# Logits of two heads from one stacked matmul, and values placed by transfers, in the cross-attention of layer 1

## The chip, the cores and the metric

The kernel runs on one core of a Trainium2 chip. Its metric is the device time of one execution in microseconds. A core has a matrix engine (TensorE, PE in the profile), a vector engine (VectorE, DVE), an activation engine (ScalarE, ACT), a general engine (GpSimd, POOL) and a queue that issues transfers (SyncE, SP). Each runs its own instruction list in order; they meet by semaphores. Transfers are carried out by 16 DMA engines that all queues share.

## What is computed

Input are 32 batches of 256 tokens with 256 features, and for each batch 77 context rows. Four blocks follow each other, each added to its input through a gate:

```python
x = x + jnp.tanh(g_xattn[0]) * _L0_xattn_ref(_layernorm(x), ctx, ctx, mask, ...)
x = x + jnp.tanh(g_ffn[0]) * _L0_ffn_ref(_layernorm(x), ...)
x = x + jnp.tanh(g_xattn[1]) * _L1_xattn_ref(_layernorm(x), ctx, Wq, Wkv, Wc)
x = x + jnp.tanh(g_ffn[1]) * _L1_ffn_ref(_layernorm(x), ...)
```

The change is in the third, with 16 heads of 16 features that share one set of keys and values:

```python
qp = jnp.einsum('bld,ed->ble', q, Wq)
idx = jnp.argmax(jnp.einsum('bld,bmd->blm', qp, kv), axis=-1)
mem = jnp.take_along_axis(kv, idx[..., None], axis=1)
mk, mv = jnp.split(jnp.einsum('bld,ed->ble', mem, Wkv), 2, axis=-1)
logits = jnp.einsum('bhld,bmd->bhlm', qh, mk) * scale
out = jnp.einsum('bhlm,bmd->bhld', jax.nn.softmax(logits), mv)
return jnp.einsum('bld,ed->ble', out, Wc)
```

Each of the 256 memory rows is one of the 77 context rows. So the kernel counts how often each context row is chosen, computes logits against the 77 rows, masks the rows with count zero, and weighs values and denominators by the counts. The fourth block is a mixture of 64 experts with top 8 routing and a shared expert.

## The kernel before

A loop over batches is software-pipelined. Pass n works on four batches: m = n + 1 (layer 0 attention), n (layer 0 feed-forward), c = n - 1 (layer 1 attention) and d = n - 2 (shared expert and routing). The order on each engine is written out by hand in `first(n)` and `second(n)`. After the loop the 64 experts run, with gathered rows.

Values in 32 bits are split into a high and a low half of 16 bits (`_h`, `_l`), and a product is a sum of three products of halves. For the layer 1 attention of batch c the order is:

- PE `c_qp` makes the queries in `ps_m`; ACT writes the high half `qp_h` (line 777) and DVE the low half `qp_l` (line 1551), feature-major: 128 rows are 8 heads of 16 features, in two column halves.
- PE `c_am`, DVE `c_argmax`, PE `c_cnt` give the counts of the context rows in `ps_tr`. DVE `c_counts` makes from them the mask row `mrow`, 4 copies of 77 columns (line 1575), and the weighted values `vc2` (line 1586).
- POOL `take_keys` makes `kb_h` and `kb_l` (lines 552, 553): the keys on 128 rows, 4 blocks of 77 columns, each block kept only on the rows of one head in each row half.
- PE `c_lg(r)`, r = 0 to 3 (128 tokens and 8 heads each), makes the logits in `ps_lg` with four products for each of two row halves of 64: mask, high-high, low-high, high-low (line 1111).
- DVE `c_max(r)` takes the maximum (line 1597), ACT `c_exp(r)` the exponential of each head (line 787), PE `c_pt` turns the probabilities (line 1126), ACT and DVE split them (lines 793, 1602), PE `c_av(r)` multiplies them by the values `vb` (line 1149), DVE `c_norm(r)` divides.
- 8 heads of 77 columns are 616 columns, turned in 5 blocks of 128. A block holds pieces of 2 or 3 heads, 12 pieces in all (`PARTS`), so the values must stand on 12 different row offsets. PE `c_vb` puts them there by 12 products with a shifted identity `wide` (line 1133), and ACT copies them to `vb` (line 797).

PE runs between these steps the layer 0 feed-forward: `b_l0` (line 1041), `b_l1` (line 1055), `b_l2` (line 1067), and the shared expert's down product `d_dn`. In `first(n)` PE's order around the logits is `b_l0(3)`, `c_cnt`, `d_dn(1)`, `c_lg(0)`, `c_vb`, `b_l1(0)`, `b_l1(1)`, `c_pt(0)`, `c_lg(1)`, `c_pt(1)`, `b_l1(2)`, transposes of batch m, `c_av(0)`, `c_lg(2)`, `c_pt(2)`, `c_pt(3)`, `d_cp`, `b_l1(3)`, `c_av(1)`, `c_lg(3)`.

SP issues the transfers of the loop: in pass n it stores the output of d (`store_x4`, line 398) and its rows for the experts (`store_rows`, line 394), then loads context (line 389) and tokens (line 385) of batch n + 2. POOL scatters token numbers into a table for the routing, 16 indirect transfers a batch (line 574).

## Time and profile before

| | |
|---|---|
| time, median of 3 runs | 1899.28 us (1893.28 to 1903.4) |
| time of the profiled execution | 1891.83 us |
| its span | 1890.1 us |
| instructions | 51981 |
| PE busy | 1683.4 us, 89% |
| DVE busy | 1320.1 us, 70% |
| ACT busy | 966.9 us, 51% |
| POOL busy | 1058.2 us, 56% |
| mean granted clock of TensorE | 0.969 |

The span covers the instructions of the one profiled execution; the time has a little around it. Busy times of PE overlap, since matmuls are pipelined and their ends are modelled: the distance between the starts of two matmuls tells more than the length of one. Line numbers are those of the kernel before. "Idle before <-" in a time line names what ended an engine's idle time.

### The profile page before, as it was taken

The page shows a single profiled execution, that of the slowest core. Times are in us where ns is not written, and L with a number is a line of the kernel's source. Part 1 is how long each engine was busy: PE and PEld are TensorE (multiplying, and loading weights), DVE is VectorE, ACT ScalarE, POOL GpSimd, SP SyncE. Part 2 cuts the span into 40 slices and gives each one's busy share as a digit, 9 for nine tenths or more (in the row PEclk, how much of TensorE's full clock was granted, in tenths as well). Part 3 has the DMA queues.
Part 4 walks back from the last instruction along what each step waited for, and adds up shares of the span by engine and source line. Part 5 has one row for each costly group of instructions (what it writes and reads, how often), then busy time and mean ns, then how long its engine had stood idle before and what let it go on. Part 6 is the DMA issues. An engine that isn't in the chain of part 4 may idle for free.

```text
span 1890.1 us, 51981 instructions
## 1 busy us (share of the span) xinstructions
PE 1683.4 (89%) x17309; PEld 1423.5 (75%) x17309; DVE 1320.1 (70%) x4615; ACT 966.9 (51%) x2803; POOL 1058.2 (56%) x1772
## 2 busy tenths in 40 slices
PE   3799999999899999999999999999999987367666
PEld 2588888888788888888888888888888875255554
DVE  4467777777677777777777777777777766245555
ACT  2355555555455555555555555555555554123332
POOL 2114555555455555555555555555555544669887
PEclk8899999999999999999999999999999998679999
DMA  4001100000000100000100000000000000158887
GB/s 130 9 9 22 21 20 20 20 20 20 20 20 20 20 20 18 21 20 20 18 17 19 20 20 20 20 20 20 20 20 20 18 14 14 47 139 203 200 200 158
DMA packets 97568, 80.15 MB, mean 42 GB/s; under 512 B 33835, under 2 KB 95224, under 8 KB 97528
## 3 DMA queue, kind: packets, MB, share of 16 engines
q1 hardware_dynamic: 68856, 60.46, 11.3%
q0 software_dynamic: 28672, 19.18, 5.7%
q8 instruction: 22, 0.36, 0.1%
q14 instruction: 18, 0.15, 0.0%
HBM read 51.63 MB, written 27.95 MB: 42 GB/s over the span
## 4 chain that ended last, share of the span: by engine, by line
PE 71%; issue 9%; ACT 6%; POOL 5%; DVE 5%; DMA 3%; POOLq 1%; SPq 0%; ACTq 0%; DVEq 0%
PE bank L1055 20%; PE bank L964 8%; PE bank L1041 6%; PE ps_yo L1067 6%; PE ps_m L964 4%; PE ps_lg L1111 4%; PE ps_yo L964 4%; ACT p L787 3%; PE ps_tr L986 3%; PE ps_lg L964 3%; PE ps_pt L1126 3%; PE ps_m L1149 2%; PE ps_pt L964 2%; PE ps_lg L1020 1%; POOL table L574 1%
## 5 line engine op out<-in xcount | busy, mean ns | idle before, releaser
L574 POOL DMA_INDIRECT table<-toki,slot x512 | 521.9, 1019 | 241.5 <-issue 205.6
L518 POOL TENSOR_TENSOR pool_pad<-pad_in 128x1 f32<-128x1 f32 x456 | 115.7, 254 | 368.4 <-PE ps_lg L1111 160.0
L787 ACT ACTIVATE p<-ps_lg,rmax 128x77 f32<-128x77 f32 x1024 | 234.8, 352 | 116.6 <-DVE rmax L1597 113.8
L1055 PE MATMUL bank<-h_h,wb 128*128 128x256 f16 x2048 | 266.1, 273 | 2.0 <-DVE h_l L1532 2.0
L1055 PE MATMUL bank<-h_l,wb 128*128 128x256 f16 x2048 | 266.2, 273 | 0.0
L1055 PEld LDWEIGHTS bank<-h_l,wb 128*128 128x128 f16 x2048 | 200.8, 98 | 23.6
L1055 PEld LDWEIGHTS bank<-h_h,wb 128*128 128x128 f16 x2048 | 193.6, 98 | 23.5 <-DVE h_l L1532 2.6
L1532 DVE SCALAR_TENSOR_TENSOR h_l<-bank,h_h 128x512 f16<-128x512 f32 x256 | 174.8, 683 | 17.1 <-ACT h_h L773 10.3
L590 POOL TENSOR_TENSOR rs<-nt,minushalf 128x2 f32<-128x2 f32 x128 | 92.5, 722 | 161.1 <-DVE nt L1501 158.5
L1597 DVE TENSOR_REDUCE rmax<-ps_lg 128x8 f32<-128x616 f32 x128 | 101.6, 794 | 84.5 <-PE ps_lg L1111 84.5
L773 ACT ACTIVATE h_h<-bank 128x512 f16<-128x512 f32 x128 | 77.1, 602 | 122.7 <-PE bank L1055 122.7
L793 ACT ACTIVATE pt_h<-ps_pt 128x384 f16<-128x384 f32 x128 | 62.7, 490 | 111.6 <-PE ps_pt L1126 111.6
L768 ACT ACTIVATE h_h<-bank 128x512 f16<-128x512 f32 x128 | 76.3, 597 | 80.5 <-PE bank L1041 79.1
L1510 DVE TENSOR_TENSOR xt_l<-ps_tr,xt_h 128x512 f16<-128x512 f32 x128 | 87.6, 685 | 41.9 <-ACT xt_h L731 41.8
L1602 DVE TENSOR_TENSOR pt_l<-ps_pt,pt_h 128x384 f16<-128x384 f32 x128 | 70.3, 549 | 65.5 <-ACT pt_h L793 65.3
L680 POOL DMA_INDIRECT out<-ey,aid x64 | 101.5, 1585 | 18.4 <-POOL pool_pad L518 8.5
L1041 PE MATMUL bank<-xt_h,wb 128*128 128x256 f16 x512 | 100.4, 279 | 9.3 <-DVE dn_l L1436 5.9
L1488 DVE BATCH_NORM_STATS2 stats<-x 128x6 f32<-128x256 f32 x256 | 96.0, 417 | 13.3 <-DMA x<-in_x 3.6
L731 ACT ACTIVATE xt_h<-ps_tr 128x512 f16<-128x512 f32 x128 | 76.6, 599 | 55.6 <-PE ps_tr L986 55.5
L1041 PE MATMUL bank<-xt_l,wb 128*128 128x256 f16 x512 | 100.3, 278 | 0.0
L964 PE MATMUL bank<-xt_h,gu_h 128*128 128x256 f16 x512 | 99.0, 275 | 0.0
L964 PE MATMUL bank<-xt_l,gu_h 128*128 128x256 f16 x512 | 98.9, 275 | 0.0
(287 smaller groups left out, 4598.3 us busy)
## 6 DMA issues: line engine op xcount, KB each, us to landing
ew<-in_egu_w SPq DMA_DIRECT2D x64, 256.0 KB
xrows<-xr SPq DMA_DIRECT2D x32, 320.0 KB, 2.3
x<-in_x SPq DMA_DIRECT2D x32, 256.0 KB
out<-x SPq DMA_DIRECT2D x32, 256.0 KB, 2.3
table<-toki,slot POOLq DMA_INDIRECT x512
ew<-in_edown_w SPq DMA_DIRECT2D x64, 128.0 KB
ctx<-in_ctxT SPq DMA_DIRECT2D x32, 77.0 KB, 1.9
stage_b<-in_k SPq DMA_DIRECT2D x1, 1024.0 KB, 8.6
```

The costliest lines, as they stand in the source:

```text
L518: return g.tensor_tensor(pool_pad[:, site:site + 1], pad_in[:, :], pad_in[:, :], ALU.mult)
L574: g.indirect_dma_start(out=table, out_offset=bass.IndirectOffsetOnAxis(ap=slot[:, t, k:k + 1], axis=0), in_=toki[:, t:t + 1], in_offset=No ...
L590: g.tensor_tensor(rs[i][:, :], nt[i][:, 0, :], minushalf[:, :], ALU.pow).then_inc(ln_root[i], 1)
L680: g.indirect_dma_start(out=out, out_offset=bass.IndirectOffsetOnAxis(ap=aid[u][:, 0:1], axis=0), in_=ey[u][:, :], in_offset=None, bounds_c ...
L787: ins = a.activation(p32[:, h * S2:(h + 1) * S2], ps_lg[:, h // HB, h % HB * S2:(h % HB + 1) * S2], ACT.Exp, bias=rmax[r % 2][:, h:h + 1])
L964: ins = mm(out_, s_, m_, start=(start and i == 0), stop=(stop and i == len(seq) - 1))
L1041: ins = mm(two(bank[j % 2])[:, m % 2, :], s_, m_, start=(k == 0), stop=(k == 3))
L1055: ins = mm(two(bank[j % 2])[:, m % 2, :], wb1[:, k, m * P:(m + 1) * P], hp[:, k, :], start=(i == 0 and k == 0), stop=(i == 1 and k == FK - 1))
L1067: ins = mm(two(ps_yo)[:, t, :], hp[:, k, t * P:(t + 1) * P], wb2[:, k, :], start=(i == 0 and k == 0), stop=(i == 1 and k == FK - 1))
L1488: last = v.bn_stats(stats[i][:, t, :], src[:, t, :])
L1532: v.scalar_tensor_tensor(hl[:, 2 * j:2 * j + 2, :], two(bank[j % 2]), 0.0, hh[:, 2 * j:2 * j + 2, :], ALU.max, ALU.subtract).then_inc(lo.s ...
L1597: v.tensor_reduce(rmax[r % 2][:, :].rearrange("p (g h) -> p g h", g=2), lg, AX, ALU.max, negate=True).then_inc(z_ok.sem, 1)
```

## The change

The queries of two neighbouring heads are stacked on 128 rows together with all that a logit needs. A tile `qs` has for each pair p of heads (32 rows of features) four bands of 32 rows: high, low, high, and a constant 65504. The key tile `kb` has two blocks of 77 columns, one for each head of the pair, and the bands high keys, high keys, low keys, and -65504 where the count is zero. One matmul of 128 rows and 154 columns then gives the logits of two heads with their mask, four of them those of 8 heads, in place of eight with 64 rows and 308 columns. The bands of `qs` are filled by 12 transfers from `qp_h` and `qp_l`, issued by SP. The values are put to their 12 row offsets by 12 transfers too, in place of PE's products and ACT's copy. `c_lg(0)` and `c_av(0)` wait for these transfers.

```diff
+            def stack_queries(b):
+                sp.wait_ge(qp_hi, b + 1)
+                w(sp, lg_rdy.sem, lg_rdy.nth(3, b - 1))
+                for at, half in ((0, qp_h), (2, qp_h), (1, qp_l)):
+                    if half is qp_l:
+                        sp.wait_ge(qp_lo, b + 1)
+                    for p in range(HB):
+                        sp.dma_start(qs[at * PR:(at + 1) * PR, p, :, :], half[p * PR:(p + 1) * PR, :, :]).then_inc(qs_in, 16)
+            def place_values(b):
+                sp.wait_ge(vc_ok, b + 1)
+                w(sp, av_rdy.sem, av_rdy.nth(3, b - 1))
+                for i, (k, h, at) in enumerate(PARTS):
+                    lo, hi = max(at, 0), min(at + S2, P)
+                    sp.dma_start(vb[lo:hi, i, :, :], vc2[lo - at:hi - at, :, :]).then_inc(vb_in, 16)
...
+            def body(n):
+                if on(n - 1):
+                    stack_queries(n - 1)
+                    place_values(n - 1)
+                if on(n - 2):
+                    store_x4(n - 2)
+                    store_rows(n - 2)
+                if on(n + 2):
+                    load_ctx(n + 2)
+                    load_x(n + 2)
+            sp.wait_ge(vb_clear, 1)
...
-                g.tensor_tensor(kb_h[:, :, :], kr_h[:, :].unsqueeze(1).to_broadcast([P, HB, S2]), hm, ALU.mult).then_inc(kb_ok, 1)
-                g.tensor_tensor(kb_l[:, :, :], kr_l[:, :].unsqueeze(1).to_broadcast([P, HB, S2]), hm, ALU.mult).then_inc(kb_ok, 1)
+                g.tensor_tensor(kb[0:2 * PR, :, :], kr_h[0:2 * PR, :].unsqueeze(1).to_broadcast([2 * PR, 2, S2]),
+                                pairmask[0:2 * PR, :].unsqueeze(2).to_broadcast([2 * PR, 2, S2]), ALU.mult).then_inc(kb_ok, 1)
...
             def c_qp(b):
                 act.wait_ge(qp_rdy, b + 1)
+                w(act, qs_in, 16 * 3 * HB * b)
...
-            def c_vb(b):
-                act.wait_ge(vb_rdy, b + 1)
-                a.activation(vb[:, :, :, :].rearrange("p s a n -> p (s a n)"), ps_tr[:, 0:len(PARTS) * 2 * VW], ACT.Copy).then_inc(vb_ok, 1)
...
-                    pe.wait_ge(kb_ok, 2 * b + 2)
+                    pe.wait_ge(kb_ok, b + 1)
                     pe.wait_ge(mrow_ok, b + 1)
+                    pe.wait_ge(qs_in, 16 * 3 * HB * (b + 1))
...
-                for i, (keys, queries) in enumerate([(mrow, None), (kb_h, qp_h), (kb_l, qp_h), (kb_h, qp_l)]):
-                    for g_ in range(2):
-                        rows = slice(g_ * 64, (g_ + 1) * 64)
-                        ins = mm(ps_lg[:, g_, 0:HB * S2], row0[rows, :] if queries is None else queries[rows, c, tt], keys[rows, :, :],
-                                 start=(i == 0), stop=(i == 3))
+                for p in range(HB):
+                    ins = mm(ps_lg[:, p // 2, p % 2 * 2 * S2:(p % 2 + 1) * 2 * S2], qs[:, p, c, tt], kb[:, :, :], start=True, stop=True)
...
-            def c_vb(b):
-                pe.wait_ge(vc_ok, b + 1)
-                for i, (k, h, at) in enumerate(PARTS):
-                    ins = mm(ps_tr[:, i * 2 * VW:(i + 1) * 2 * VW], wide[:, P - at:2 * P - at], vc2[:, :, :].rearrange("p a n -> p (a n)"),
-                             start=True, stop=True)
-                ins.then_inc(vb_rdy, 1)
...
                 if r == 0:
-                    pe.wait_ge(vb_ok, b + 1)
+                    pe.wait_ge(vb_in, 16 * len(PARTS) * (b + 1))
...
             def c_counts(b):
+                dve.wait_ge(handoff, b + 1)
+                w(dve, lg_rdy.sem, lg_rdy.nth(3, b - 1))
+                v.tensor_tensor(kb[2 * PR:3 * PR, :, :], kr_l[2 * PR:3 * PR, :].unsqueeze(1).to_broadcast([PR, 2, S2]),
+                                pairmask[2 * PR:3 * PR, :].unsqueeze(2).to_broadcast([PR, 2, S2]), ALU.mult)
                 dve.wait_ge(cnt_rdy, b + 1)
-                v.tensor_scalar(mrow[:, :, :], ps_tr[:, 2 * P:2 * P + S2].unsqueeze(1).to_broadcast([P, HB, S2]),
-                                0.0, NEG, ALU.is_equal, ALU.mult).then_inc(mrow_ok, 1)
+                v.tensor_scalar(kb[3 * PR:P, :, :], ps_tr[3 * PR:P, 2 * P:2 * P + S2].unsqueeze(1).to_broadcast([P - 3 * PR, 2, S2]),
+                                0.0, -BIG, ALU.is_equal, ALU.mult).then_inc(mrow_ok, 1)
                 cch.did(v.tensor_copy(cnt[:, :], ps_tr[0:S2, 3 * P:3 * P + 1]))
                 cch.wait()
-                w(dve, vb_rdy, b)
+                w(dve, vb_in, 16 * len(PARTS) * b)
...
+            v.memset(qs[3 * PR:P, :, :, :], BIG)
+            v.memset(vb[:, :, :, :], 0.0).then_inc(vb_clear, 1)
             dve.wait_ge(consts2, 26)
             body(-1)
```

Here HB = 4 is the number of head pairs, PR = 32 the rows of a pair, S2 = 77, P = 128. Besides, POOL no longer builds `wide` and `row0` before the loop, a wait on `vb_ok` in three places of PE becomes one on `vc_ok`, and the semaphore `tok_ok` is merged into `slots_ok`.

## Rows read from the trace of the kernel before

**Rows 1.** Windows: us, busy and (x) of PE, PEld, DVE, ACT, POOL; granted clock; DMA; GB/s.

```profile
700.00:1200.00 500.00, 489.51 (x5291) 418.24 (x5290) 383.32 (x1330) 288.84 (x837) 284.50 (x501) 1.00 0.08 19
```

**Rows 2.** Time line of SP's queue, 760:850: start, length, engine, line, operation.

```profile
771.47 0.40 SPq L398 DMA_DIRECT2D out<-x  x1
...
819.03 0.40 SPq L398 DMA_DIRECT2D out<-x  x1
```

**Rows 3.** Time line of PE, 815:830, around the first logits of a batch.

```profile
816.80 0.27 PE L964 MATMUL ps_yo<-dn_h,ac_l 128*128 128x256 f16 x1
817.00 0.30 PE L1111 MATMUL ps_lg<-mrow,row 64*128 64x308 bf16 x2
...
817.63 0.47 PE L1133 MATMUL ps_tr<-vc,wide 77*128 77x34 f16 x12
817.95 1.03 PE L1055 MATMUL bank<-h_h,wb 128*128 128x256 f16 x8
...
821.55 0.55 PE L1126 MATMUL ps_pt<-ident,p 128*128 128x128 f32 x3
...
829.33 0.30 PE L1111 MATMUL ps_lg<-mrow,row 64*128 64x308 bf16 x2
```

**Rows 4.** Time line of ACT, 810:830: high queries, exponentials of logits 0 and 2.

```profile
811.24 0.60 ACT L777 ACTIVATE qp_h<-ps_m 128x512 f16<-128x512 f32 x1 [0.41 <-PE ps_m L964]
...
819.66 1.83 ACT L787 ACTIVATE p<-ps_lg,rmax 128x77 f32<-128x77 f32 x8 [3.46 <-DVE rmax L1597]
...
827.44 1.83 ACT L787 ACTIVATE p<-ps_lg,rmax 128x77 f32<-128x77 f32 x8
```

**Rows 5.** Time line of DVE, before the loop and 811:819.

```profile
17.29 0.75 DVE L1472 TENSOR_SCALAR wb<-wb,sg 128x2048 f16<-128x2048 f16 x1
...
811.87 0.69 DVE L1551 SCALAR_TENSOR_TENSOR qp_l<-ps_m,qp_h 128x512 f16<-128x512 f32 x1 [0.31 <-ACT qp_h L777]
...
817.96 0.88 DVE L1697 SCALAR_TENSOR_TENSOR x<-ps_yo,sgc,x 128x256 f32<-128x256 f32 x2
818.75 0.79 DVE L1597 TENSOR_REDUCE rmax<-ps_lg 128x8 f32<-128x616 f32 x1
```

**Rows 6.** Time line of SP's queue where transfers are issued back to back.

```profile
2.33 0.47 SPq L376 DMA_DIRECT2D stage<-in_wk  x1
2.84 0.47 SPq L376 DMA_DIRECT2D stage<-in_wv  x1
...
7.73 0.43 SPq L409 DMA_DIRECT2D bqk<-in_bk  x1
8.21 0.43 SPq L410 DMA_DIRECT2D mT<-in_maskT  x1
...
1668.95 0.37 SPq L449 DMA_DIRECT2D ew<-in_egu_w  x1
1669.36 0.47 SPq L450 DMA_DIRECT2D ew<-in_edown_w  x1
```

**Rows 7.** DMA issues: tiles, queue, operation, count, KB each, median us to landing.

```profile
xrows<-xr SPq DMA_DIRECT2D x32, 320.0 KB, 2.3
...
ctx<-in_ctxT SPq DMA_DIRECT2D x32, 77.0 KB, 1.9
```

**Rows 8.** Time line of PE at three places; in brackets idle time before and releaser.

```profile
93.83 1.87 PE L1055 MATMUL bank<-h_h,wb 128*128 128x256 f16 x8 [0.22 <-DVE h_l L1532]
95.49 1.78 PE L1055 MATMUL bank<-h_l,wb 128*128 128x256 f16 x8
97.11 1.04 PE L1055 MATMUL bank<-h_h,wb 128*128 128x256 f16 x8
...
1526.12 0.63 PE L986 MATMUL ps_tr<-ident,xn 128*128 128x128 f32 x4 [2.40 <-ACT xn L726]
...
1565.87 1.05 PE L1067 MATMUL ps_yo<-wb,h_h 128*128 128x256 f16 x8 [1.42 <-DVE h_l L1532]
```

**Rows 9.** Windows of PE alone: us, busy (x), granted clock, DMA share, GB/s.

```profile
1528.00:1529.00 1.00, 1.00 (x7) 0.50 0.02 1
```

More of the change, by code:

```diff
@@ L34 @@
 HS = 1.0 / 32
-NEG = -1e30
+BIG = 65504.0
+PR = 2 * DH
 XD = 4
@@ L130, in build @@
         before16 = sb("before16", [P, P], F16)
-        row0 = sb("row0", [P, P], BF16)
         iota_k = sb("iota_k", [P, S2])
-        wide = sb("wide", [S2, 3 * P], F16)
         ebase = sb("ebase", [P, E])
         headmask = sb("headmask", [P, HC])
-        halfmask = sb("halfmask", [P, HB])
+        pairmask = sb("pairmask", [P, 2])
         pad_in = sb("pad_in", [P, 1])
@@ L202, in build @@
         kr_h, kr_l = sb("kr_h", [P, S2], F16), sb("kr_l", [P, S2], F16)
-        kb_h, kb_l = sb("kb_h", [P, HB, S2], F16), sb("kb_l", [P, HB, S2], F16)
+        kb = sb("kb", [P, 2, S2], F16)
+        qs = sb("qs", [P, HB, C2, S], F16)
         vpc = sb("vpc", [S2, DH])
@@ L272, in build @@
         bools_ok = sem("bools_ok")
+        vb_clear = sem("vb_clear")
         small_dma = sem("small_dma")
@@ L426, in _ @@
             load_split(8)
-            load_ctx(1)
-            load_x(1)
-            load_ctx(2)
-            load_x(2)
-            load_ctx(3)
-            load_x(3)
-            store_x4(0)
-            store_rows(0)
-            load_ctx(4)
-            load_x(4)
-            with sp.Fori(3, NB - 2) as n:
-                store_x4(n - 2)
-                store_rows(n - 2)
-                load_ctx(n + 2)
-                load_x(n + 2)
-            for b in range(NB - 4, NB - 1):
-                store_x4(b)
-                store_rows(b)
+            def body(n):
[9 more added lines that the diff above has]
+            sp.wait_ge(vb_clear, 1)
+            for n in range(-1, 3):
+                body(n)
+            with sp.Fori(3, NB - 2) as n:
+                body(n)
+            for n in range(NB - 2, NB + 1):
+                body(n)
             store_rows(NB - 1)
@@ L470, in _ @@
             g.memset(before16[:, :], 1.0).then_inc(consts2, 1)
-            g.memset(row0[:, :], 0.0).then_inc(consts2, 1)
             g.memset(headmask[:, :], 1.0).then_inc(consts2, 1)
-            g.memset(wide[:, :], 0.0).then_inc(consts2, 1)
-            pool.wait_ge(consts2, 5)
+            pool.wait_ge(consts2, 3)
             g.affine_select(out=ident[:, :], in_=ident[:, :], compare_op=ALU.not_equal, fill=1.0,
@@ L479, in _ @@
                             base=0, pattern=[[1, P]], channel_multiplier=-1).then_inc(consts2, 1)
-            g.affine_select(out=row0[:, :], in_=row0[:, :], compare_op=ALU.not_equal, fill=1.0,
-                            base=0, pattern=[[0, P]], channel_multiplier=1).then_inc(consts2, 1)
             g.affine_select(out=headmask[:, :], in_=headmask[:, :], compare_op=ALU.is_ge, fill=0.0,
                             base=0, pattern=[[-DH, HC]], channel_multiplier=1).then_inc(consts2, 1)
-            g.affine_select(out=wide[:, :], in_=wide[:, :], compare_op=ALU.not_equal, fill=1.0,
-                            base=P, pattern=[[-1, 3 * P]], channel_multiplier=1).then_inc(consts2, 1)
-            pool.wait_ge(consts2, 10)
+            pool.wait_ge(consts2, 6)
             g.affine_select(out=headmask[:, :], in_=headmask[:, :], compare_op=ALU.is_gt, fill=0.0,
                             base=DH, pattern=[[DH, HC]], channel_multiplier=-1).then_inc(consts2, 1)
-            g.affine_select(out=row0[:, :], in_=row0[:, :], compare_op=ALU.not_equal, fill=1.0,
-                            base=-P // 2, pattern=[[0, P]], channel_multiplier=1).then_inc(consts2, 1)
-            pool.wait_ge(consts2, 12)
-            g.tensor_tensor(halfmask[:, :], headmask[:, 0:HB], headmask[:, HB:HC], ALU.add).then_inc(consts2, 1)
+            pool.wait_ge(consts2, 7)
+            g.tensor_tensor(headmask[:, 0:HB], headmask[:, 0:HB], headmask[:, HB:HC], ALU.add).then_inc(consts2, 1)
+            pool.wait_ge(consts2, 8)
+            g.tensor_tensor(pairmask[:, :], headmask[:, 0:2], headmask[:, 2:HB], ALU.add).then_inc(consts2, 1)
             g.iota(iota_k[:, :], pattern=[[1, S2]], base=0, channel_multiplier=0,
@@ L513, in _ @@
             g.memset(pool_pad[:, :], 0.0).then_inc(consts2, 1)
-            pool.wait_ge(consts2, 30)
+            pool.wait_ge(consts2, 26)
             def plain(site):
@@ L973, in transposes @@
                     else:
-                        w(pe, vb_ok, b - 1)
+                        w(pe, vc_ok, b - 1)
                 elif i == 1:
@@ L1198, in d_cp @@
                 elif isinstance(b, int) and b + 3 >= NB:
-                    pe.wait_ge(vb_ok, b + 2)
+                    pe.wait_ge(vc_ok, b + 2)
                 else:
@@ L1335, in last_batch @@
                 d_dn(1, b)
-            pe.wait_ge(consts2, 30)
+            pe.wait_ge(consts2, 26)
             pe.wait_ge(setup_lo, 5)
```

22 lines of the change are left out of this document (8 added, 14 removed).

## Prediction

> **What bounds the kernel now.** I read the stretches first: from 700 to 1200 us PE is busy for 489.51 of 500 us at a granted clock of 1.00, the other engines far less [rows 1]. So PE sets the pace of the loop over batches; what PE does not have to do is gained, and what PE has to wait for is lost, unless a wait that is there already takes it up. The same transfer comes 47.56 us later in the next batch (771.47, 819.03) [rows 2], and 32 batches of 47.56 us are 1522 of the 1890.1 us.
>
> Then PE in order of time around the first logits of a batch [rows 3]. The shared down product ends near 816.91 (last start 816.80, and 0.11 of stream), the eight logit matmuls start at 817.00, the twelve that place the values at 817.63, the dense product at 817.95, the first transposes of probabilities at 821.55. The reader is to see that eight matmuls of 308 columns fill only about 0.53 us, because the two row halves run side by side, but that the step from 816.91 to 817.63 is 0.72: about 0.09 on either side is lost where PE goes over to 64 rows and back. Last, what the logits wait for: ACT writes the high queries from 811.24 to 811.84 [rows 4]. They are used at 817.00, 5.16 us later.
>
> **The change part by part, for one batch.**
>
> *Logits on PE.* Removed: 4 times 8 matmuls, each time a step of 0.72. Added: 4 times 4 matmuls of 128 rows and 154 columns. No row has 154 columns. A 256-column matmul costs 0.109 us of stream ((1.03 - 0.27) / 7), a 34-column one 0.027 ((817.95 - 817.63) / 12) [rows 3]; between them 154 columns come to about 0.07, four to 0.28. The step falls by 0.44.
>
> *Values.* Twelve matmuls go, 817.63 to 817.95, 0.32 us. ACT's copy of them (not on the path) goes too.
>
> *What of this reaches the end.* First stretch: from the start of logits 0 to the first transposes is 4.55 us now (817.00 to 821.55). With the new logits and no values it is 0.28 + 3.48 for the dense product (32 matmuls of 0.109) = 3.76. The 0.12 us in which PE waited for the exponentials (ACT from 819.66 for 1.83, to 821.49) [rows 4] goes, as logits (0.5 with the pipe), maximum (0.79) [rows 5], exponentials (1.83) and three hand-overs need about 3.3 us, less than 3.76. Gain 0.79. Second: logits 1 give 0.40. Third: logits 2 give nothing. Logits 3 start at 829.33 [rows 3] right behind the exponentials of logits 2 (827.44 + 1.83 = 829.27) [rows 4]; those follow a chain on DVE that runs without a hole since the maximum of logits 1, so what PE saves it waits for. Fourth: logits 3 give 0.37. Sum 1.56 us a batch. Bounds: 1.15 if PE still loses the 0.09 on both sides, 2.0 if logits 2 count as well.
>
> *Queries put to their rows.* Added on SP: twelve transfers of 32 rows, eight behind the high queries, four behind the low ones, which DVE has written by 812.56 [rows 5], before the ninth is issued. Logits 0 wait for all twelve, and PE is an in-order queue: the dense product, its DVE and ACT work and every later batch stand behind that wait. SP wakes 0.19 after what it waits for (x4 ends on DVE at 817.96 + 0.88 = 818.84 [rows 5], the store is issued at 819.03 [rows 2]). A queue of fixed small issues goes at 0.475 each (7.73 to 8.21); a pair in the last stage at 0.41 (1668.95 to 1669.36), the first weights at 0.51 (2.33 to 2.84) [rows 6]. A landing takes 1.9 (ctx, into SBUF) to 2.3 (xrows, 320 KB) from the issue [rows 7]. No row goes from SBUF to SBUF: I bound it by 1.4 (estimate: ctx less about 0.5, as no HBM read stands in it) and 2.3, and take 1.9, the nearest row. So: 811.84 + 0.19 + 11 x 0.475 + 1.9 + 0.05 = 819.2, against 817.00. PE waits 2.2 us. Ends: 0.41 and 1.4 give 818.0, a wait of 1.0; 0.51 and 2.3 give 820.0, a wait of 3.0. The queue is free at 811.84 (its last transfer is x, issued in the batch before), so nothing comes on top.
>
> The Trainium skill (DMA: Bandwidth & Descriptors, "Issuing engines are not separate DMA queues") says that the sequencer's time to initiate a DMA is usually small beside the DMA itself. By that rule the queries would be there by 814, before 817.00, and the sum would be that of rival C; this trace speaks against it, with an issue time of 0.475 eleven times over against a landing of 1.9.
>
> *Values put to their rows.* Twelve more transfers, behind the first twelve on SP and behind the values (ready at about 817.2). They issue from 817.7 and land at 817.7 + 5.2 + 1.9 = 824.8. The first product with values comes 6.8 us after the start of logits 0, at 826.0. Hidden, by 1.2 us; they show only from an issue of about 0.56 us on, since twelve of them then outlast 6.8 us.
>
> *Others queued behind on SP.* The store of x4, now issued at 819.03, goes behind both groups to about 823.5; its buffer is written again a batch later. The store of rows waits for the routing that DVE makes later anyway. Context and x loads come after both. All free.
>
> *DVE and POOL.* POOL makes one small key tile in place of two, 1 us less and not on the path. DVE gets one small multiply (0.2 to 0.3) and its mask tile is half as wide (about 0.15 less): both before PE needs them now that PE waits for queries until 819.2. At no wait they would matter by 0.1. The new waits (ACT and DVE for the transfers of the batch before) were met 30 us earlier. The merged semaphore of token and slot costs nothing.
>
> *Before the loop.* DVE clears the stacked queries and the value tile while PE waits for DVE: 0.75 for 2048 elements of 16 bits [rows 5], so about 1 us, at most 2.5, once.
>
> *TensorE's clock.* The stall of 2.2 us is itself a risk. In this trace an idle time of 2.40 before 1526.12 was followed by a granted clock of 0.50 (1.2 of 2.4 GHz) at 1528, an idle time of 1.42 before 1565.87 by none [rows 8, 9]. What a loss costs: in batch 0, 16 matmuls took 97.11 - 93.83 = 3.28 us in place of 1.75, so 1.5 to 1.6 us [rows 8]. The last gap ahead of that one was only 0.22, so what stands around a gap counts too. My stall is nearer to 2.40 than to 1.42; bounds are no batch and every batch. I take a little over half of them, 0.55 x 1.6 = 0.9 us a batch.
>
> *Sum.* 2.2 - 1.56 + 0.9 = +1.54 us a batch, x 32 = 49 us, with the clear 50. Against the profiled execution's own time of 1891.8 us that is 1942; the median of the runs shown lies 7.4 us above it, and the same 50 on 1899.3 gives 1949.
>
> **The rivals.**
>
> A. *Stall, no clock loss.* 2.2 - 1.56 = +0.64, x 32 = 21 us: 1920. For it: PE is dense on both sides of the stall. The Trainium skill (TensorE: Matmul & The Clock Gate, "Why this matters for your kernels") warns only of idle gaps longer than mine. Against it: the 2.40 above.
>
> B. *The transfers are quick* (the faster side). Place: the last query transfer against 817.00 + 1.56. It decides at an issue and landing that end before 818.56. With 0.41 and 1.4 the wait is 1.0, too short to cost the clock by the 1.42 row: 1.0 - 1.56 = -0.5 a batch, -17 us: 1882. For it: no HBM stands in these transfers. Against it: even so it takes both lower ends at once.
>
> C. *No stall at all*: the twelve issues overlap, and the last query lands before 817.00. Then logits 0 start as before, but their maximum stands behind x4 on DVE and starts at 818.75 as now [rows 5], so the exponentials end at 821.49 and the first transposes start at 821.55. The 0.79 of the first stretch is not gained; 0.77 is left: -25 us, 1874. Against it: the issue rows.
>
> D. *Slow transfers.* An issue of 0.51 or more, 2.3 to land, the wait 3.0 and the clock lost in nearly every batch (+1.4): 3.0 - 1.56 + 1.4 = +2.8, x 32 = 91 us: 1990. With an issue of 0.6 the values come late as well. For it: there are many more transfers than the traced loop has, and no row shows twelve in a burst inside it.
>
> E. *The change doesn't do what it says*: the transfers coincide with something that makes PE wait anyway, within 9 us of now.
>
> **How the numbers follow.** Forecast 36%, A 20%, D 17%, B 14%, C 6%, E 7%. The likeliest is 1949, its own range (0 to all batches with the clock lost, 1.15 to 2.0 saved) 1910 to 1975. For 8 in 10 the range must take in most of B and D: 1888 to 1990. A measurement of this kernel can tell about 0.5%, 9.5 us, from no change. Faster by more than that (below 1890): C and most of B, 15%. Within: E, the rest of B and the low edge of A, 16%. Slower: 69%.
>
> **What would show it.** SP: 24 new issues a batch, the first at 0.2 us behind the high queries, 0.41 to 0.51 apart. PE: a wait of about 2.2 us before the first logits, its releaser the query transfers, none before the first product with values; logit groups of four with 0.07 between them. Granted clock below 1.00 in some slices of the loop. The period of a batch 49.1 against 47.56. If the wait is under 1.5 us, or the clock stays at 1.00, the forecast's size is wrong; if PE waits for values, the order on SP was mis-costed.

## The result, and the profile after

| | before | after |
|---|---|---|
| time, median of 10 runs each on one chip | 1893.7 us | 2047.24 us |
| ratio, 95% interval | | 1.0806 [1.0786, 1.0827] |
| span of the profiled execution | 1890.1 us | 2046.4 us |
| mean granted clock | 0.969 | 0.936 |
| usual distance of two batches | 47.6 us | 51.9 us |

The changed kernel is 8.1% slower: 153.5 us, or 4.80 us for each of the 32 batches. The prediction had said 1949 us, +1.54 a batch, and its range ended at 1990.

The windows of the changed kernel first (columns as in [rows 1]). The second line is one us inside the dense product behind the first logits.

```profile
700.00:1200.00 500.00, 448.14 (x4592) 385.44 (x4591) 352.34 (x1211) 259.54 (x759) 249.16 (x450) 0.96 0.12 25
...
846.00:847.00 1.00, 1.00 (x7) 0.69 (x6) 0.92 (x7) 1.00 (x5) 0.82 (x1) 0.50 0.07 7
```

PE was busy for 489.51 of the 500 us before; now 448.14, and at a granted clock of 0.96 where it was 1.00. So PE still sets the pace, but it stands for about a tenth of the time, and part of its work runs at a granted clock of 0.50, which is 1.2 GHz. No other engine took its place: all are less busy than before. The waits of PE name what it stands for (columns: engine, tile and line, what ended the wait; us in total, times, longest).

```profile
PE ps_lg L1116 <- DMA qs<-qp_l: 122.7, 32, 6.4
...
PE ps_m L1145 <- DMA vb<-vc: 26.4, 23, 4.2
```

The queries are late in all 32 batches, by 3.8 us in the mean; the values in 23. Next SP's queue, the counterpart of [rows 2], through one batch:

```profile
835.31 4.99 SPq L401 DMA_DIRECT2D qs<-qp_h  x8
840.35 2.50 SPq L401 DMA_DIRECT2D qs<-qp_l  x4
842.95 9.45 SPq L409 DMA_DIRECT2D vb<-vc  x12
852.69 0.42 SPq L418 DMA_DIRECT2D out<-x  x1
```

Eight issues take 4.99 us and four 2.50, which is 0.63 each; the twelve of the values take 9.45, 0.79 each. The 24 hold the queue for 17 us. The line views of the two source lines give the duration of one issue (min/median/max in ns):

```profile
L401 SPq DMA_DIRECT2D qs<-qp_l x128: 575/591/601, 96.2 to 1738.7; - x128
...
L409 SPq DMA_DIRECT2D vb<-vc x384: 622/751/1689, 98.7 to 1748.0; - x192
```

The time lines of ACT (high queries), DVE (ahead of layer 0's last low half) and PE of the same batch; compare [rows 3, 4]. It is one of the longer batches, 52.7 us to the next one.

```profile
834.58 0.60 ACT L789 ACTIVATE qp_h<-ps_m 128x512 f16<-128x512 f32 x1 [0.63 <-PE ps_m L971]
```

```profile
839.35 0.33 DVE L1571 TENSOR_TENSOR kb<-kr_l,pairmask 32x154 f16<-32x154 f16 x1
839.69 0.32 DVE L1574 TENSOR_SCALAR kb<-ps_tr 32x154 f16<-32x154 f32 x1
```

```profile
840.13 0.27 PE L971 MATMUL ps_yo<-dn_h,ac_l 128*128 128x256 f16 x1
844.33 0.69 PE L1116 MATMUL ps_lg<-kb,qs 128*128 128x154 f16 x4 [3.93 <-DMA qs<-qp_l]
844.82 1.91 PE L1062 MATMUL bank<-h_h,wb 128*128 128x256 f16 x8
846.53 1.92 PE L1062 MATMUL bank<-h_l,wb 128*128 128x256 f16 x8
848.23 1.88 PE L1062 MATMUL bank<-h_h,wb 128*128 128x256 f16 x8
849.94 1.04 PE L1062 MATMUL bank<-h_l,wb 128*128 128x256 f16 x8
850.82 0.49 PE L1130 MATMUL ps_pt<-ident,p 128*128 128x128 f32 x3
851.15 0.43 PE L1116 MATMUL ps_lg<-kb,qs 128*128 128x154 f16 x4
851.41 0.38 PE L1130 MATMUL ps_yo<-ident,p 128*128 128x128 f32 x2
```

PE is through with the shared down product at 840.24 (840.13 and 0.11 of stream) and starts the logits at 844.33: 4.09 us of stall, in the place where the prediction had 2.2. Then the matmuls have twice their length for some 5 us: eight of them take 1.71 from start to start (844.82 to 846.53) where they took 0.87 before. The second logits show the price of four matmuls at the full clock: 0.26 from start to start (851.15 to 851.41), which the prediction took as 0.28.

### The profile page after: what moved, and what is told of

It reads as the page before. It is cut to its first block, busy times and chain, and to the rows that moved or that the text cites. A ratio compares the mean times of both kernels' runs of the same rounds, so it can differ in the third digit from the quotient of the medians.

```text
span 2046.4 us, 51100 instructions
## 1 busy us (share of the span) xinstructions
PE 1683.1 (82%) x16413; PEld 1434.1 (70%) x16413; DVE 1339.7 (65%) x4649; ACT 953.6 (47%) x2771; POOL 1025.8 (50%) x1736
## 4 chain that ended last, share of the span: by engine, by line
PE 46%; SPq 19%; issue 13%; ACT 6%; POOL 5%; DMA 5%; DVE 5%; POOLq 1%; another core or an unknown queue 0%; ACTq 0%; DVEq 0%
PE bank L1062 13%; SPq L401 10%; SPq L409 8%; PE bank L971 7%; PE ps_yo L1074 5%; PE ps_m L971 4%; PE ps_lg L971 3%; ACT p L799 3%; PE ps_tr L993 2%; POOL table L585 2%; DMA vb<-vc 2%; PE ps_m L1145 2%; PE bank L1048 2%; PE ps_pt L1130 2%; PE ps_pt L971 2%
## 5 line engine op out<-in xcount | busy, mean ns | idle before, releaser
L585 POOL DMA_INDIRECT table<-toki,slot x512 | 516.1, 1008 | 254.9 <-issue 212.8
L1062 PE MATMUL bank<-h_h,wb 128*128 128x256 f16 x2048 | 301.1, 296 | 1.8 <-DVE h_l L1527 1.8
L1062 PE MATMUL bank<-h_l,wb 128*128 128x256 f16 x2048 | 289.9, 289 | 0.0
L1062 PEld LDWEIGHTS bank<-h_h,wb 128*128 128x128 f16 x2048 | 212.5, 106 | 37.7 <-DVE h_l L1527 2.3
L1062 PEld LDWEIGHTS bank<-h_l,wb 128*128 128x128 f16 x2048 | 213.4, 104 | 36.2
L1116 PE MATMUL ps_lg<-kb,qs 128*128 128x154 f16 x512 | 61.5, 248 | 126.0 <-DMA qs<-qp_l 122.7
L1116 PEld LDWEIGHTS ps_lg<-kb,qs 128*128 128x128 f16 x512 | 37.7, 103 | 138.8 <-DMA qs<-qp_l 112.1
```

The lines of the kernel that those rows point to most:

```text
L585: g.indirect_dma_start(out=table, out_offset=bass.IndirectOffsetOnAxis(ap=slot[:, t, k:k + 1], axis=0), in_=toki[:, t:t + 1], in_offset=No ...
L1062: ins = mm(two(bank[j % 2])[:, m % 2, :], wb1[:, k, m * P:(m + 1) * P], hp[:, k, :], start=(i == 0 and k == 0), stop=(i == 1 and k == FK - 1))
```

## The experiments

Every time stands beside runs of the kernel before on the same chip, and ratios are against those. "Usual batch" is the distance of two batches, from first logits to first logits, that recurs most often in the profiled execution. It is near the lower end: in the kernel before 21 of 30 distances are within 0.1 us of 47.6, in the changed kernel only 10 within 0.1 of 51.9, and the others are mostly longer. The means are 48.1 and 52.9.

**1. Queries only.** The changed kernel, with the values put to their rows by PE and ACT again.

```diff
-                    place_values(n - 1)
...
+            def c_vb(b):
+
+                pe.wait_ge(vc_ok, b + 1)
...
```

> The changed kernel with the values put to their rows by PE and ACT again, so that only the queries go by transfers. Theory 1 (SP's issue of the twelve query transfers, 0.63 us each, and their landing hold the first logits, and PE's clock falls after that wait): the wait of about 4 us before the first logits stays, so 2030 to 2045 us; the two sets of transfers overlap and the second costs almost nothing alone. Theory 2 (the cost is shared between the two sets in proportion to their transfers): about half of the loss goes, 1970 us.

Measured: 2050.75 us, ratio 1.0753 [1.0668, 1.0837]; inside the first expectation by the ratio (2036 us where the kernel before takes 1893.7); usual batch 51.9 us, the same as with both groups of transfers. The waits of PE:

```profile
PE ps_lg L1115 <- DMA qs<-qp_l: 121.8, 31, 6.4
```

The queries alone bring nearly the whole loss, and the wait for them is what it was.

**2. Values only.** The kernel before, with only the values put to their rows by transfers.

```diff
-                    c_vb(c)
...
+                    place_values(n - 1)
```

> The kernel before, with only the values put to their rows by the twelve transfers. Theory 1: they are ready at about 0.2 us behind the counts, are issued 0.79 us apart, and land some 3 us after PE wants them for its first product with values; with the clock lost in part of the batches 1960 to 2030 us, nearly as slow as both sets together. Theory 2 (proportional): 1970 us. If the values were hidden, as the prediction had it: 1893 us or a little below.

Measured: 2054.96 us, ratio 1.0775 [1.0698, 1.0851]. Worse than either expectation. The waits and SP's queue:

```profile
PE ps_m L1144 <- DMA vb<-vc: 90.2, 32, 5.4
```

```profile
790.64 9.53 SPq L398 DMA_DIRECT2D vb<-vc  x12
```

The values come 2.8 us too late in the mean of the 32 batches. So each half of the change alone costs what the two cost together: in the changed kernel the stall for the queries moves the first product with values back, and gives the values the time that they lack. The rest of these 149 us beside 90 of stall has two parts that the trace shows. PE waits 15.3 us in all for layer 0's low half (32 times); before, the twelve value matmuls stood in that time. And the clock falls behind more than half of these waits of 2.7 us, from 803 to 805 us for instance: most batches without a fall are 50.8 us long, many with one 52.0 to 52.3.

**3. The price of one issue.** The kernel before, with bursts of twelve transfers on SP behind its end, each burst once the one before had landed. Ahead of them only one semaphore is merged into another. One run, 1986.65 us. The first two bursts:

```diff
+            for i in range(12):
+                count(sp.dma_start(b_dst[i % 4 * 32:i % 4 * 32 + 32, i, :], b_src_[(i + 1) % 4 * 32:(i + 1) % 4 * 32 + 32, i % 4, :]))
+            landed()
+            for i in range(12):
+                count(sp.dma_start(b_dst[i % 4 * 32:i % 4 * 32 + 32, i, :].bitcast(F32), x[i][0:32, :]))
+            landed()
...
```

> The kernel before, with bursts of twelve transfers on SP after all its work, each burst waited for: 32 rows of 1 KB within SBUF (as the queries), 32 rows of 1 KB from HBM, 32 rows of 68 bytes within SBUF, 128 rows of 1 KB, the twelve pieces of the values, 77 rows of 68 bytes, 64 rows of 68 bytes, 16 rows of 1 KB, and 32 rows onto the same partitions. If an issue is slow because source and destination are both in SBUF, the one from HBM takes 0.43 and all others 0.6. If it is the number of rows, 128 rows take longer than 32 and 16 take less. If it is a row count that is no multiple of 16, only the values' pieces and the 77 rows take 0.75, and 64 rows take 0.6.

SP's queue there; each line is twelve issues into SBUF. L476: 32 rows of 1 KB from SBUF. L479: the same from HBM. L482: 32 rows of 68 bytes from SBUF. L485: 128 rows of 1 KB. L489: the twelve pieces of the values. L492: 77 rows of 68 bytes.

```profile
1903.24 7.55 SPq L476 DMA_DIRECT2D wb<-gu_h  x12
1912.06 5.45 SPq L479 DMA_DIRECT2D wb<-in_x  x12
1919.01 7.48 SPq L482 DMA_DIRECT2D wb<-gu_h  x12
1927.65 7.61 SPq L485 DMA_DIRECT2D wb<-gu_h  x12
1936.76 9.55 SPq L489 DMA_DIRECT2D wb<-gu_h  x12
1947.44 9.54 SPq L492 DMA_DIRECT2D wb<-gu_h  x12
```

From SBUF to SBUF one issue takes 0.63 us, from HBM to SBUF 0.45. It isn't the source alone: the store of x4 reads SBUF too, and its issue lasts 0.40 before ([rows 2]) and 0.42 after (852.69 above), where one of SBUF to SBUF lasts 0.59. What is dear is a transfer with both ends in SBUF. Neither the bytes (L482) nor four times the rows (L485) change the price, and onto the same rows it is the same (7.47 for twelve, not shown). 77 rows take 0.80, while 64 rows (7.74 for twelve, not shown) and 16 rows (7.50) take nearly the common price. Of these counts 77 alone is no multiple of 16; no other such count was tried by itself. The landing is quick: the burst of L479 starts 8.82 us after the first issue of L476; less eleven issues (6.92) that leaves 1.9 us from the last issue.

**4. No transfer waited for.** The changed kernel with all 24 transfers issued into tiles that nobody reads. It leaves out the attention of layer 1: logits and products use constant tiles.

```diff
-                        sp.dma_start(qs[at * PR:(at + 1) * PR, p, :, :], half[p * PR:(p + 1) * PR, :, :]).then_inc(qs_in, 16)
+                        sp.dma_start(qs2[at * PR:(at + 1) * PR, p, :, :], half[p * PR:(p + 1) * PR, :, :]).then_inc(qs_in, 16)
...
-                    pe.wait_ge(qs_in, 16 * 3 * HB * (b + 1))
```

> The changed kernel, all 24 transfers issued as before but into tiles that nobody reads; logits and products with values use constant tiles, so the attention's result is left out. The waits of PE for the transfers are gone, the load on SP and on the DMA engines stays. Theory 1: 1865 to 1875 us, the gain of 0.77 us a batch that the prediction had for no stall. Rival (contention: the transfers slow the scatters, the loads or PE's own operands): it stays well above 1895 us.

Measured: 1908.4 us, ratio 1.0014 [0.9983, 1.0045]; usual batch 47.4 us. The stalls are the loss: without them the traffic of 24 transfers costs nothing that can be seen in the usual batch. But the gain isn't there either. The first theory had 0.77 us a batch and the trace shows 0.2. PE around the first logits:

```profile
829.12 0.43 PE L1118 MATMUL ps_lg<-kb,qs 128*128 128x154 f16 x4
830.59 1.05 PE L1065 MATMUL bank<-h_h,wb 128*128 128x256 f16 x8 [1.04 <-DVE h_l L1527]
...
834.30 0.55 PE L1132 MATMUL ps_pt<-ident,p 128*128 128x128 f32 x3
```

The dense product waits 1.04 us for the low half of layer 0, which DVE makes behind the two new operations of 0.33 us on 32 partitions (they stand in place of one of 0.46). Before the change the eight logits and twelve value matmuls filled nearly all of that time. The stretch from the first logits to the first transposes, 4.55 us before, is 5.18 here (829.12 to 834.30).

**5. The low keys on ACT.** Experiment 4, again without the attention of layer 1, with DVE's multiply made by two ACT operations in an idle stretch.

```diff
-                v.tensor_tensor(kb[2 * PR:3 * PR, :, :], kr_l[2 * PR:3 * PR, :]...)
...
+                for j in range(2):
+                    ins = a.activation(kb[2 * PR:3 * PR, j, :], kr_l[2 * PR:3 * PR, :], ACT.Identity, scale=pairmask[2 * PR:3 * PR, j:j + 1])
```

> The kernel with all 24 transfers issued into tiles that nobody reads, logits and values taken from constant tiles (the attention of layer 1 is left out), and with the low keys made by ScalarE in an idle stretch in place of VectorE. Theory 1 (with the DMA wait gone, what remained is VectorE's two operations of 0.33 us ahead of layer 0's low half, for which TensorE waited 1.04 us): against the 1908 us of the same kernel with the low keys on VectorE this is faster by 0.3 to 0.5 us a batch, 10 to 17 us: 1891 to 1898 us where the kernel before takes 1900. Rival (the transfers' traffic costs it, by contention): no change, above 1903 us.

Measured: 1897.31 us, ratio 1.0000 [0.9983, 1.0017]; usual batch 47.1 us. The usual batch moves by 0.3, as expected; the total moves by 0.1% where 10 to 17 us were expected, and by the intervals of the two ratios that can't be told from nothing. So the most that the change could have brought, had its transfers been free, is about 0.5 us in a usual batch, and no measurable time. What the usual batches gain, longer ones take back. In the profiled execution two batches of 51.9 and 54.5 us stand where the kernel before has 47.6 and 48.1. In the second, one scatter of POOL was late:

```profile
855.52 0.99 POOL L588 DMA_INDIRECT table<-toki,slot  x1 [7.71 <-issue]
```

PE waits 5.36 us behind it, for tokens that POOL's next operations help to normalise. Experiment 4 has the same with 8.20 us; at that place the kernel before and the other experiments have 2.7. Whether the unread transfers cause it is open, so that traffic costs nothing is shown for the usual batch only.

**6. TensorE kept busy in the stall (changed kernel).** 36 unread matmuls of 256 columns ahead of the wait.

```diff
+                    for i in range(36):
+                        mm(two(ps_m)[:, i % 2, :], wb0[:, i % 2, i % 8 * P:(i % 8 + 1) * P], xt_h[1][:, i % 2, :], start=True, stop=True)
                     pe.wait_ge(qs_in, 16 * 3 * HB * (b + 1))
```

> The changed kernel with 36 extra matmuls of 256 columns (3.8 us at the full clock) put on TensorE between the last product of the shared expert and the wait for the stacked queries; their result is overwritten unread. They fit into the 3.9 us in which TensorE waits there. Theory 1 (the idle stretch lowers the granted clock, so that the work after it runs at half speed for some 5 us): with TensorE busy the granted clock stays at 1.00 there, the logits start at the same point, four of them take 0.4 us and no longer 0.7, and a batch is shorter by 1.3 to 1.7 us: 42 to 54 us in all, a time near 2000 us where the kernel before takes 1900. Rival (the clock is no part of the loss, the late queries alone are): the time stays within 5 us of the changed kernel's, or grows where the extra matmuls reach past the landing.

Measured: 2070.24 us, ratio 1.0916 [1.087, 1.0963]: slower than the changed kernel, so the expectation missed: it had the time fall to about 2000. The waits tell why:

```profile
PE ps_m L1147 <- DMA vb<-vc: 81.3, 32, 4.3
...
PE ps_lg L1118 <- DMA qs<-qp_l: 4.8, 4, 2.1
```

Behind the queries the clock stayed up, but what PE gained it spent standing for the values, which SP's queue brings no sooner: the wait for them grew by 54.9 us (26.4 to 81.3), which is 32 times 1.7. In the changed kernel the lost clock was hiding that second stall. It is 2.5 us long in nearly all batches now, and behind more than half of them the clock falls there, as at 1346.88:

```profile
1349.00:1350.00 1.00, 1.00 (x7) 0.67 (x6) 1.00 (x3) 1.00 (x7) 0.00 (x0) 0.50 0.00 0
```

Most batches without such a fall are 51.9 us long, as the usual one of the changed kernel, most of those with one 53.3. The run doesn't price the clock behind the queries, so it was done again without the values' transfers:

**7. The same with the values by PE.** The kernel of experiment 1 with the edit of experiment 6.

```diff
+                    for i in range(36):
+                        mm(two(ps_m)[:, i % 2, :], wb0[:, i % 2, i % 8 * P:(i % 8 + 1) * P], xt_h[1][:, i % 2, :], start=True, stop=True)
```

> The changed kernel with the values placed by matmuls again (so nothing later waits for SP's queue), plus 36 extra matmuls of 256 columns on TensorE between the shared expert's last product and the wait for the queries, which take 4.0 us at the full clock and fill the wait of 3.9 us; their result is overwritten unread. Theory 1 (the long wait costs a second time, since the clock is granted at half for some 5 us behind it): the usual batch falls from 51.9 to 50.2 to 50.6 us and the time from 2051 to 1995 to 2010 us, where the kernel before takes 1900. Rival (the time behind the wait isn't set by the clock but by something else that is late): the batch stays at 51.9 and the time above 2040 us.

Measured: 1994.45 us, ratio 1.0471 [1.0432, 1.051]; usual batch 50.2 us. PE:

```profile
922.91 4.09 PE L1108 MATMUL ps_m<-xt_h,wb 128*128 128x256 f16 x36
926.88 0.44 PE L1117 MATMUL ps_lg<-kb,qs 128*128 128x154 f16 x4
927.15 0.46 PE L1138 MATMUL ps_tr<-vc,wide 77*128 77x34 f16 x12
927.46 1.03 PE L1061 MATMUL bank<-h_h,wb 128*128 128x256 f16 x8
...
930.95 0.49 PE L1131 MATMUL ps_pt<-ident,p 128*128 128x128 f32 x3
```

Against experiment 1 the usual batch is 1.7 us shorter and the ratio 2.8 points lower, with 36 matmuls more to do. That is the price of the clock, and the usual batch is the one that was expected; the ratio is a little better than expected.

**8. The same transfers, cheaper to issue.** Experiment 1 with the twelve transfers read from rows of x in HBM into an unread tile; PE waits for them as before. It leaves out the attention of layer 1.

```diff
-                        sp.dma_start(qs[at * PR:(at + 1) * PR, p, :, :], half[p * PR:(p + 1) * PR, :, :]).then_inc(qs_in, 16)
...
+                        sp.dma_start(qs2[at * PR:(at + 1) * PR, p, :],
+                                     x[bass.ds(b, 1), p * PR:(p + 1) * PR].rearrange("o r d -> (o r) d")).then_inc(qs_in, 16)
```

> The changed kernel with the values placed by matmuls again, where each of the 12 transfers of queries keeps its size (32 rows of 1 KB), its place in SP's order and its waits, but reads rows of x in HBM in place of the query tiles, into a tile that nobody reads; TensorE still waits for all 12, and the stack is a constant (the attention of layer 1 is left out). Only the issue changes, from 0.62 us each to the 0.42 us that a read from HBM took in the row of bursts. Theory 1 (12 issues on one queue, each at its price by source, are the wait): the issues take 5.0 us in place of 7.5, the wait falls from 3.9 to about 1.5 us, the clock stays granted at full, and the usual batch is 47.9 to 48.3 us: 1915 to 1930 us where the kernel before takes 1900. Rival (the number of transfers counts, or their traffic on the DMA engines, whatever one issue takes): 51 to 52 us a batch and above 2030 us.

Measured: 1979.41 us, ratio 1.0405 [1.0358, 1.0453], between the two expectations. SP and PE:

```profile
918.01 5.68 SPq L402 DMA_DIRECT2D qs<-in_x  x12
```

```profile
1128.78 0.44 PE L1117 MATMUL ps_lg<-kb,qs 128*128 128x154 f16 x4 [2.32 <-DMA qs<-in_x]
...
1129.36 1.03 PE L1063 MATMUL bank<-h_h,wb 128*128 128x256 f16 x8
...
1177.35 0.44 PE L1117 MATMUL ps_lg<-kb,qs 128*128 128x154 f16 x4 [2.18 <-DMA qs<-in_x]
...
1177.93 1.61 PE L1063 MATMUL bank<-h_h,wb 128*128 128x256 f16 x8
1179.34 1.92 PE L1063 MATMUL bank<-h_l,wb 128*128 128x256 f16 x8
```

An issue took 0.47 here (5.68 / 12), a little more than in the burst, and the wait fell from 3.8 us to between 2.1 and 2.6 in 23 batches. That is the prediction's own case: 0.475 for an issue, 2.2 us of wait. The clock then goes both ways. Behind the wait of 2.32 the matmuls keep their length, behind that of 2.18 they double. Most batches are 48.5 to 48.7 us long in the first case and 50.1 to 50.5 in the second; the second came in 11 of the 23.

**9. Two queues.** Experiment 1 with four of the twelve transfers issued by ACT, around its last Relu of layer 0.

```diff
-                    for p in range(HB):
+                    for p in range({0: HB, 2: 2, 1: 2}[at]):
                         sp.dma_start(qs[at * PR:(at + 1) * PR, p, :, :], half[p * PR:(p + 1) * PR, :, :]).then_inc(qs_in, 16)
...
+            def c_stack(b, at, half):
...
+                for p in range(2, HB):
+                    a.dma_start(qs[at * PR:(at + 1) * PR, p, :, :], half[p * PR:(p + 1) * PR, :, :]).then_inc(qs_in, 16)
```

> The changed kernel with the values placed by matmuls again, and of the 12 transfers of queries 4 issued by ScalarE (2 in its idle stretch ahead of the fourth Relu of layer 0, 2 behind it), 8 by SP. Theory 1 (one queue's issue of 0.63 us each sets when the queries are there): SP's last issue comes 2.5 us earlier, ScalarE's last one ends 1.6 us earlier than SP's did, so TensorE's wait falls from 4.0 to about 2.4 us and the time from 2051 to about 1995 to 2005 us where the kernel before takes 1900. If ScalarE's issues delay its fourth Relu, part of it goes again. Rival (the 16 DMA engines, or the landing, set it): the wait stays at 4 us and the time above 2040 us.

Measured: 1923.59 us, ratio 1.0165 [1.0126, 1.0203]; usual batch 48.0 us. ACT's queue, PE, and a window behind PE's wait:

```profile
883.90 1.31 ACTq L792 DMA_DIRECT2D qs<-qp_l  x2
```

```profile
887.04 0.44 PE L1127 MATMUL ps_lg<-kb,qs 128*128 128x154 f16 x4 [1.60 <-DMA qs<-qp_l]
...
889.00:890.00 1.00, 1.00 (x11) 0.90 (x10) 0.48 (x5) 1.00 (x6) 0.69 (x2) 1.00 0.58 187
```

Four issues moved take 3.9 us off a batch, far more than expected. The wait falls from 3.8 to 1.6, which is 2.2; with it the clock's 1.7 goes, as it is granted in full behind every usual wait of 1.6. Together that is the 3.9. The expectation had a wait of 2.4 us, and only the shorter wait in its sum: it priced neither a wait as short as 1.6 nor the clock that returns with it.

**10. Five by ACT, low keys by ACT.** Experiment 9 with one more high transfer moved and the edit of experiment 5.

```diff
-                    for p in range({0: HB, 2: 2, 1: 2}[at]):
+                    for p in range({0: HB, 2: 1, 1: 2}[at]):
```

> The changed kernel with the values placed by matmuls again, of the 12 transfers of queries 5 issued by ScalarE (3 of the high halves in its idle stretch, 2 of the low ones behind its fourth Relu), 7 by SP, and the low keys made by two ScalarE operations in that stretch in place of VectorE. Theory 1: SP's last issue ends 0.6 us earlier than with 8, so the wait falls from 1.6 to about 1.0 us, which VectorE's lighter load (0.5 us earlier for layer 0's low half) no longer hides; usual batch 47.6 to 48.0 us, time 1900 to 1918 us where the kernel before takes 1900. Rival (ScalarE's issues delay its fourth Relu and with it layer 1): 48.5 us a batch or more, above 1930 us.

Measured: 1931.8 us, ratio 1.0129 [1.0082, 1.0177]; usual batch 47.8 us, wait 1.4 where 1.0 was expected. The usual batch is inside the expectation, the time isn't: this kernel has two long batches in its profiled execution, 53.9 and 53.2 us where the kernel before has 47.6. PE waits 3.2 us for the queries in the one and 4.2 for normalised tokens in the other; why these are late is open.

**11. Through DRAM, with five transfers.** Experiment 1 with the low keys on ACT, each half of the queries written to DRAM once and read back for all four head pairs in one transfer.

```diff
-                    for p in range(HB):
-                        sp.dma_start(qs[at * PR:(at + 1) * PR, p, :, :], half[p * PR:(p + 1) * PR, :, :]).then_inc(qs_in, 16)
...
+                    sp.dma_start(qd[half is qp_l], half[:, :, :].rearrange("p c s -> p (c s)")).then_inc(out_, 16)
...
+                    sp.dma_start(qs[at * PR:(at + 1) * PR, :, :, :].rearrange("r p c s -> r p (c s)"),
+                                 qd[low].rearrange("(p r) n -> r p n", r=PR)).then_inc(qs_in, 16)
```

> A version made to beat both: values placed by matmuls as before, low keys made by ScalarE, and the queries stacked with 5 transfers a batch in place of 12: each half is written to DRAM once (128 rows), and read back three times with all four head pairs in one transfer. Theory 1: high queries written 0.6 us after they are made, landed 1.9 us later, low ones some 0.7 us behind; three reads issued at 0.4 us each and landed 1.9 us on: 5.3 to 5.9 us after the high queries, where TensorE is ready at 5.1. So a wait of 0.2 to 0.8 us, no fall of the clock in most batches, and a saving of 0.3 to 0.9 us a batch against before: 1880 to 1905 us where the kernel before takes 1900. Rival (a transfer through DRAM takes 2.5 us or more each way): the wait is 1.5 us or more and the clock falls after it, above 1940 us.

Measured: 1923.59 us, ratio 1.014 [1.0101, 1.0178], outside both expectations. Two batches on SP's queue:

```profile
1125.69 0.35 SPq L399 DMA_DIRECT2D qd<-qp_h  x1
1126.37 0.34 SPq L399 DMA_DIRECT2D qd<-qp_l  x1
1127.43 1.27 SPq L402 DMA_DIRECT2D qs<-qd  x3
```

```profile
887.18 0.35 SPq L399 DMA_DIRECT2D qd<-qp_h  x1
887.85 0.34 SPq L399 DMA_DIRECT2D qd<-qp_l  x1
891.29 1.27 SPq L402 DMA_DIRECT2D qs<-qd  x3
```

In 22 of the 32 batches the reads are issued 1.7 to 2.0 us after the first write; the usual one of these has no wait for the queries and is 47.0 us long, 0.5 less than before. In the other ten SP issues the reads 2.8 to 9.3 us after that write, and most of these cost several us. The waits for the queries come to 39.6 us in 13 batches. None of the versions beats the kernel before.

## Why the prediction was wrong

**Its mechanism held, three of its sizes did not.** PE stalls at the first logits until the last of twelve queued transfers has landed, then runs a while at the lower clock, and the saving on matmuls can't pay for that. In usual batches the parts now are: -0.2 of saving (experiment 4), +2.8 of stall (50.2 of experiment 7 against 47.4 of experiment 4), +1.7 of clock (experiments 1 and 7): +4.3, which is 51.9 against 47.6. The stall counts 2.8 here and not 3.8, since it also covers the 1.04 us for which PE waits in experiment 4. The other 0.5 of the mean of 4.80 lies in the longer batches (the mean distance is 0.5 above the usual one before, 1.0 after) and wasn't taken apart.

**The step that failed first: "a queue of fixed small issues goes at 0.475 each".** It is 0.63 here. All three rows that bounded it (0.41 to 0.51) go from HBM to SBUF, while the transfers of the change have both ends in SBUF; the burst shows 0.45 and 0.63 for the two kinds. The prediction said that no row goes from SBUF to SBUF, but used this only for the landing. The landing was taken from the nearest row and was right: 1.9 against 2.03 in the changed kernel (last issue at 842.25 in the chain of waits, landed at 844.28). With the prediction's sum and the measured terms, 11 x (0.63 - 0.475) = 1.7 and 0.13, the 2.2 us of wait become 4.0; 4.09 were measured. Experiment 8 put the assumed price back and got the assumed wait. The bound of 3.0 was too low for the same reason: a price of another kind of transfer was taken as an end of the range for this one. The lower end of the landing, 1.4, rested on 0.5 for an HBM read that no row shows, and nothing came near it. Rival D named an issue of 0.51 or more; its mechanism came, with a larger price still, so that 1990 was not enough.

The Trainium skill (DMA: Bandwidth & Descriptors, "Issuing engines are not separate DMA queues") says that initiating DMAs on several engines saves only the sequencer's time, usually small beside the DMA itself. The first half is what experiment 9 uses. The second holds here for one transfer, 0.63 us beside a landing of 2.0, and not for a burst: twelve issues take 7.5 us, and moving four of them took 3.9 us off the usual batch.

**Values "hidden, by 1.2 us".** Wrong by the same term, and by a second one: their pieces have 77 rows and cut ones, and take 0.79 us to issue. 11 x (0.79 - 0.475) = 3.5 us more than the sum had, against a cover of 1.2, leaves 2.3 exposed; experiment 6 shows 2.5 and experiment 2 2.7 in the usual batch. The prediction gave the point from which the values show, 0.56 us an issue, and it was passed. In the changed kernel only 23 batches wait for them, 26.4 us in all, since the queries' stall and the lower clock cover most of it; experiment 6 took that cover away and the wait rose to 81.3 us.

**Clock: "0.55 x 1.6 = 0.9".** The price of one loss was right (1.7 measured), the share was not: with a stall of 3.8 us the clock falls behind every wait of the changed kernel's trace but one, the only short one (2.24 us). At the stall that the prediction assumed, experiment 8 shows the loss in 11 of 23 batches. So 0.55 fits 2.2 us, though it was a choice between two rows and not worked out, and it failed with the stall's size. Rival A, a stall without loss, is what a stall of 1.6 us gives (experiment 9), not one of 2.2. The Trainium skill (TensorE: Matmul & The Clock Gate, "Why this matters for your kernels") warns of idle gaps longer than the 2.2 us that the prediction had. The 3.8 us here agree with it; the waits of 2.1 to 2.6 us in experiment 8, about half of which were followed by the lower clock, show that the clock can fall behind shorter ones too.

**The gain.** The sum 1.56 was for a stall as cover, and experiment 7, where the matmuls fill the stall and keep the full clock, agrees with its first part: from the first logits to the first transposes it takes 4.07 us (926.88 to 930.95) with the twelve value matmuls still there; less their 0.31 that is 3.76, the prediction's number. What failed is the gain without a stall. Rival C had 0.77 for logits 1 and 3 and an unchanged first stretch; experiment 4 has 0.2, as that stretch is 0.63 longer there (5.18 against 4.55). The step was "at no wait they would matter by 0.1": DVE's two new operations take 0.33 and 0.32 us in place of 0.46, and PE, done with its logits sooner, waits for the low half that DVE makes behind them. Without one of the two the stretch is 4.85 and the gain 0.5 (experiment 5, 776.91 to 781.76), so the operations are one half of the miss. The other is the low half itself, which had only just been in time for the dense product at 817.95 in the kernel before:

```profile
817.10 0.69 DVE L1532 SCALAR_TENSOR_TENSOR h_l<-bank,h_h 128x512 f16<-128x512 f32 x1
```

**What was right:** that PE bounds the loop, that a wait at the first logits is the rival that decides, its place and releaser, the logit groups of four at 0.07 each, that the stores and loads queued behind on SP are nowhere among PE's long waits.

## What to carry to other kernels

Many small transfers on one queue are priced by their issues, not by their bytes: count them, take the time of one from a row with the same kind of memory at both ends and a like number of rows, and compare the sum with the time between the data and its reader. If no such row exists, a row of another kind gives no bound. And when a stall or a slow stretch sits ahead of a second late transfer, it hides that one: taking away the first alone can bring nothing or less (experiment 6), so each half of a change has to be tried alone as well.

## What the runs showed of the hardware that was not expected

- An issue on SP's queue takes 0.63 us from SBUF to SBUF, with rows of 68 bytes or 1 KB and nearly the same for 16, 32, 64 and 128 rows; with 77 rows it took 0.80. From HBM to SBUF it takes 0.45 (32 rows of 1 KB). A store from SBUF to HBM keeps the queue for 0.40 to 0.42.
- ACT's queue takes about the same (1.31 for two in experiment 9), beside SP's; the Relu beside them (883.89) took 0.60 us, as the one in the changed kernel did.
- A read that waits for the end of a write to DRAM was issued 1.7 to 2.0 us after that write in 22 batches and 2.8 to 9.3 in ten. The waits for the SBUF-to-SBUF transfers of experiment 9 lie between 1.45 and 1.67 us in all batches behind 640 us but two.
- The same stall of 2.1 to 2.6 us, at the same place of each batch, was followed by the lower clock about every second time. One of 3.7 us or more in the changed kernel always, one of 1.6 us in no usual batch of experiment 9.
